# Sums of the attention stage kept three tiles to a PSUM bank, two groups at a time

### Which function is being tuned?

```python
def _L2_gnn_ref(x, edges, Wq, Wk, Wv, Wek, Wev, W_exp, W_out, edge_index):
    ...
    ex = jnp.exp(attn - mx[src])
    denom = jax.ops.segment_sum(ex, src, num_segments=n)
    attn = ex / denom[src]
    out_e = attn[:, :, None] * (v + ev)
    agg = jax.ops.segment_sum(out_e, src, num_segments=n)
    out = (v_nodes - agg).reshape(n, EH * HD) @ W_out
    return out
...
h = jnp.maximum(_layernorm(x, axis=-1), 0.0)
x = x + _L2_gnn_ref(h, edge_attr_128, L2_gnn_Wq, L2_gnn_Wk, L2_gnn_Wv, L2_gnn_Wek, L2_gnn_Wev, L2_gnn_W_exp, L2_gnn_W_out, edge_index)
```

### Which lines change?

`p_sum` is laid out anew: two whole groups, each in three banks of PSUM with three tiles of 136 numbers to a bank (the last bank of a group holds two). It takes six banks where it took four. The group's place goes by the buffer number `h`. TensorE waits once in a group, for all adds of the group two back. It signals `summed` three times a group, at each bank's end, and those who wait for it count in threes; VectorE waits for it three times among its eight adds in place of two.

```diff
--- before.py
+++ after.py
@@ -1689,10 +1689,15 @@
     vv, expT = s.sb("vv", [P, L, G, D]), s.sb("expT", [G * H, L, P])
     wv = s.sb("wv", [P, 2, G, W])
     hot = s.sb("hot", [P, 2, G, P])
-    p_ex, p_sum = s.ps("p_ex", [P, 2, 512]), s.ps("p_sum", [P, 2, 4, 256])
+    p_ex, p_sum = s.ps("p_ex", [P, 2, 512]), s.ps("p_sum", [P, 2, 3, 512])
     landed = [s.sem(f"landed{q}") for q in range(L)]
     t_ready, ex_ready, wv_ready, hot_ready, summed, added, tick, cleared = (
         s.sem(n) for n in ("t", "ex", "wv", "hot", "summed", "added", "tick", "cleared"))
+
+    def at(h, j):
+
+        return p_sum[:, h, j // 3, j % 3 * W:(j % 3 + 1) * W]
+
     with nc.Block() as block:
         @block.sync
         def _(sp):
@@ -1725,12 +1730,12 @@
                 for h in range(2):
                     g = i * 2 + h
                     act.wait_ge(t_ready, g + 1)
-                    act.wait_ge(summed, 2 * g + 2)
+                    act.wait_ge(summed, 3 * g + 3)
                     nc.scalar.copy(wv[:, h, :, D:W], p_ex[:, h, 0:G * H].rearrange("p (j h) -> p j h", h=H)).then_inc(ex_ready, 1)
 
         @block.vector
         def _(dve):
-            dve.sem_inc(added, G)
+            dve.sem_inc(added, 2 * G)
             nc.vector.memset(K.sums[:], 0.0).then_inc(cleared, 1)
             dve.wait_ge(cleared, 1)
 
@@ -1743,15 +1748,15 @@
 
                 blk = load_values(nc, DVE, K.srt_blk[0:1, bass.ds(g * G, G)], NB)
                 if not last:
-                    dve.wait_ge(summed, 2 * g + 4)
+                    dve.wait_ge(summed, 3 * g + 6)
                     dve.sem_inc(tick, 1)
                     one_hots(g + 1, 1 - h)
                 for j in range(G):
-                    if j % 4 == 0:
-                        dve.wait_ge(summed, 2 * g + j // 4 + 5)
-                    dve.wait_ge(added, (g + 1) * G + j)
+                    if j % 3 == 0:
+                        dve.wait_ge(summed, 3 * g + j // 3 + 7)
+                    dve.wait_ge(added, (g + 2) * G + j)
                     node = K.sums[:, bass.ds(blk[j], 1), :].rearrange("p a f -> p (a f)")
-                    nc.vector.tensor_tensor(out=node, in0=node, in1=p_sum[:, j // 4, j % 4, 0:W], op=ALU.add).then_inc(added, 1)
+                    nc.vector.tensor_tensor(out=node, in0=node, in1=at(h, j), op=ALU.add).then_inc(added, 1)
 
             one_hots(0, 0)
             with nc.vector.Fori(0, NG2 // 2 - 1) as i:
@@ -1762,7 +1767,7 @@
 
         @block.tensor
         def _(pe):
-            pe.sem_inc(summed, 4)
+            pe.sem_inc(summed, 6)
 
             def turn(g, q, loads):
 
@@ -1774,11 +1779,11 @@
 
                 pe.wait_ge(wv_ready, g + 1)
                 pe.wait_ge(hot_ready, g + 1)
-                for c in range(2):
-                    pe.wait_ge(added, g * G + 4 * c + 4)
-                    for j in range(4 * c, 4 * c + 4):
-                        mm = nc.tensor.matmul(p_sum[:, c, j % 4, 0:W], hot[:, h, j, :], wv[:, h, j, :], start=True, stop=True)
-                    mm.then_inc(summed, 1)
+                pe.wait_ge(added, (g + 1) * G)
+                for j in range(G):
+                    mm = nc.tensor.matmul(at(h, j), hot[:, h, j, :], wv[:, h, j, :], start=True, stop=True)
+                    if j in (2, 5, G - 1):
+                        mm.then_inc(summed, 1)
 
             turn(0, 0, 1)
             with nc.tensor.Fori(0, NG2 // L - 1) as i:
```

### What did one profiled run look like?

One profiled execution on the slowest core, in us unless ns is written; L12 is line 12 of the kernel. 1 busy time (PEld: TensorE's weight loads), 2 busy tenths in 40 slices (PEclk: granted clock), 3 DMA queues, 4 the chain that ended last, 5 costly groups with the idle time before them and its releaser, 6 DMA issues. The chain is left out here.

```text
span 7254.3 us, 118644 instructions
## 1 busy us (share of the span) xinstructions
PE 4763.6 (66%) x26591; PEld 3939.0 (54%) x26592; DVE 3859.0 (53%) x11994; ACT 1450.8 (20%) x3346; POOL 3637.7 (50%) x3791
## 2 busy tenths in 40 slices
PE   6668777777787972333334898888227674666666
PEld 4546666666665752333333676766216664566565
DVE  7835555555556924333335555555266665444443
ACT  6624444444441011000002111111000001111111
POOL 0035555555553104777771677777213332777773
PEclk9856677767767955556566888888656665655657
DMA  2024444444444401222221788888923332222221
GB/s 68 1 73 133 131 133 136 131 131 133 136 129 98 102 16 51 52 52 52 52 52 40 222 240 238 238 238 238 110 66 101 100 97 56 59 59 59 59 59 44
DMA packets 792143, 758.99 MB, mean 105 GB/s; under 512 B 228247, under 2 KB 658041, under 8 KB 791977
## 3 DMA queue, kind: packets, MB, share of 16 engines
q1 hardware_dynamic: 644600, 440.67, 23.3%
q0 software_dynamic: 138544, 314.22, 15.2%
q10 hardware_dynamic: 8960, 3.68, 0.2%
HBM read 581.35 MB, written 176.88 MB: 105 GB/s over the span
## 5 line engine op out<-in xcount | busy, mean ns | idle before, releaser
L1142 POOL DMA_INDIRECT sum_rows<-table,sum_idx x1664 | 1573.9, 946 | 867.7 <-issue 515.7
L877 POOL DMA_INDIRECT by_src<-edges_rows,edges_pos x832 | 903.6, 1086 | 818.5 <-issue 508.9
L1396 POOL DMA_INDIRECT edges_kv<-kv,edges_idx x896 | 850.0, 949 | 466.7 <-issue 269.1
L1179 DVE TENSOR_TENSOR a_acc<-a_acc,sum_p_sum 128x128 f32 x1664 | 476.5, 286 | 759.1 <-PE sum_p_sum L1215 754.9
L1215 PE MATMUL sum_p_sum<-sum_hot,sum_rows 128*128 128x128 f32 x1664 | 387.5, 427 | 678.7 <-DMA sum_rows<-table,sum_idx 678.7
L1215 PEld LDWEIGHTS sum_p_sum<-sum_hot,sum_rows 128*128 128x128 f32 x1664 | 359.8, 328 | 706.5 <-issue 706.5
L1215 PE MATMUL sum_p_sum<-sum_hot,sum_msg 128*128 128x128 f32 x1664 | 384.5, 425 | 381.2 <-ACT sum_msg L1227 381.2
L681 PE MATMUL edges_p_first<-edges_place,edges_src_lo_hotT 128*128 128x49 f32 x1664 | 355.3, 380 | 366.1 <-DVEq L809 359.3
L1215 PEld LDWEIGHTS sum_p_sum<-sum_hot,sum_msg 128*128 128x128 f32 x1664 | 359.4, 328 | 403.1 <-issue 403.1
L681 PEld LDWEIGHTS edges_p_first<-edges_place,edges_src_lo_hotT 128*128 128x128 f32 x1664 | 325.3, 291 | 390.9 <-DVEq L809 374.2
L1489 DVE TENSOR_TENSOR edges_kv<-edges_kv,edges_p_e 128x512 f32<-128x512 f32 x448 | 294.3, 683 | 442.1 <-DMA edges_kv<-kv,edges_idx 311.6
(11 more groups left out here) (351 smaller groups left out, 9209.7 us busy)
## 6 DMA issues: line engine op xcount, KB each, us to landing
edges_attr<-by_src SPq DMA_DIRECT2D x112, 512.0 KB
v<-edges_kv SPq DMA_DIRECT2D x112, 512.0 KB, 4.0
sum_vv<-v SPq DMA_DIRECT2D x112, 512.0 KB, 3.9
edges_attr<-in_attr128T SPq DMA_DIRECT2D x104, 512.0 KB
edges_src_b<-in_src_row SPq DMA_DIRECT2D x104, 512.0 KB
sum_rows<-by_src SPq DMA_DIRECT2D x112, 264.0 KB, 3.0
edges_src_b<-rel SPq DMA_DIRECT2D x112, 256.0 KB
edges_dst_b<-dst SPq DMA_DIRECT2D x104, 256.0 KB
```

The costliest lines, as they stand in the source:

```text
L877: nc.gpsimd.indirect_dma_start(Dr.by_src0, bass.IndirectOffsetOnAxis(pos[:, h, j:j + 1], 0), rows[:, h, j, :], None).then_inc(scattered[h] ...
L1142: nc.gpsimd.indirect_dma_start(rows[:, h, j, :], None, Dr.table, bass.IndirectOffsetOnAxis(idx[:, h, j:j + 1], 0)).then_inc(fetched[h], 16)
L1179: nc.vector.tensor_tensor(out=window, in0=window, in1=p_sum[:, j // 4, j % 4, :], op=ALU.add).then_inc(added, 1)
L1396: nc.gpsimd.indirect_dma_start(kv[:, q, j, :], None, Dr.kv, bass.IndirectOffsetOnAxis(idx[:, q, j:j + 1], 0)).then_inc(fetched[q], 16)
```

### What were the times without the change?

| what | value |
|---|---|
| time, median of 3 runs | 7266.87 us (7256.5 to 7274.62) |
| the profiled execution's own time | 7255.52 us |
| its span | 7254.3 us |
| first and last products of this stage (L1780) | 5385.8 to 6000.6 us |
| L1780 PE MATMUL, busy and mean of one | 402.9 us, 403 ns, x1792 |
| L1754 DVE adds, busy and mean of one | 264.2 us, 295 ns, x896 |
| L1719 POOL products, busy and mean of one | 219.2 us, 1957 ns, x112 |
| granted TensorE clock, stretches of this stage | 0.62 to 0.69 |
| TensorE busy, 5650 to 5750 us | 69.34 us |
| VectorE busy, 5650 to 5750 us | 63.39 us |
| GpSimd busy, 5650 to 5750 us | 35.26 us |

### What happened to the run time?

The edit hardly moved the run time (+0.12%).

The changed kernel takes 7271.79 us (median of 32 runs, 7258.66 to 7283.96) against 7262.13 us for the kernel before (32 runs, 7253.54 to 7276.97): a ratio of 1.0012, with a 95% interval of 1.0007 to 1.0018. It is slower by 9.7 us, about 0.13%.

A forecast was written before the change was run, and what follows sets the result against it. VectorE alone was taken to fill the stage's 5.5 us cycle over 112 groups; 0 us for the removed wait and +10 us for one-hots held by GpSimd gave 7277 us, range 7255 to 7325.

The forecast's parts named there:

- within 0.3%: Outcome class for the whole kernel's time, given chance 0.62, beside faster 0.06 and slower 0.32.
- The wait that the change removes saves nothing: TensorE's wait for four adds: products start about 1.6 us earlier without it, but it is off the path, 0 us.
- the loads of eight block numbers into registers: VectorE's gaps before one-hots, 0.87 and 1.19 us, read as register loads left alone; if TensorE's, up to 69 us would go.
- The main cause of the slowdown: At the high clock, GpSimd's product runs from 3.2 to 5.1 us after the one-hots' end and holds the next one-hots.
- 22 groups at the high clock: Some 20% of 112 groups, from TensorE's mean of 403 ns between 434 and 279; one-hots held 0.85 us, 19 us in all.
- the clock turns within groups: Reason for counting only half of the 19 us of held one-hots, giving +10 us.
- The strongest way to slower: GpSimd gets in before the one-hots in nearly every group, costing 1.1 us each, 123 us, for 7390 us.
- at the low clock the one-hots were first: At TensorE's low clock, VectorE's one-hots go ahead of GpSimd's product by 0.1 to 0.4 us and lose nothing.

### Why was the prediction right, and where it was not?

The prediction was 7277 us with a range of 7255 to 7325 and 0.62 on "within 0.3%"; the time was 7271.79 us, 9.7 us more than before, where 10 us more was forecast.

- **The wait that the change removes saves nothing: right.** The prediction held that TensorE's wait for the last group's adds is off the path. VectorE alone fills the cycle of about 5.5 us: one-hots 1.23 us, eight adds 3.36 us, and gaps of 0.87 and 1.18 us in turn before the next one-hots. With TensorE's products made early and GpSimd kept out of the way, the stage took 617.0 us against 619.9 us before, so freeing TensorE from the adds of the last group was worth under 3 us, and 2.0 us of these are one-hots at the stage's start that GpSimd held before and not then. The profile names TensorE as the cause of many of these gaps, and that was rightly disbelieved: behind a group at the high clock, where TensorE's products ended at 5714.63 us, the one-hots began only at 5716.70, after the same gap of 1.17 us. The prediction read the gaps as the loads of eight block numbers into registers. No run took the loads away, but the trace of the kernel before shows them: the view of the line that reads the numbers, L65, on VectorE, 5375 to 6010 us (ns min/median/max, first and last start), has one load record per group, with a median of 0.60 us. One lies wholly or in part in each gap before the one-hots, which begin 0.16 to 0.36 us behind its end; no more than that is left for a wait for TensorE.

```profile
L65 DVEq TENSOR_LOAD <-k_srt_blk x112: 594/599/642, 5384.1 to 5999.5; - x112
```

- **The main cause of the slowdown: right, and shown.** TensorE's products start about 1.3 us earlier. TensorE's clock has two levels: at the low one a group's products take 4.0 us, at the high one now 2.1 us. So at the high clock GpSimd's product, which follows their end by 0.7 us, starts before the next one-hots, and VectorE stands until GpSimd is done. The one-hots took 160.1 us in all where they took 139.3, and that makes up the stage's 18.9 us (638.8 against 619.9). Holding GpSimd until the first add after the one-hots took the one-hots to 137.3 us and the time from 7265.64 to 7245.72 us (the kernel before, run beside them, took 7258.19 us). Holding it until the seventh add made the two meet in every group: one-hots 196.6 us, 7300.16 us. The adds, one operand of which is in PSUM, had a mean of 294 or 295 ns in every one of these kernels.

- **The rule behind it.** The Trainium skill's page "SBUF — State Buffer", section "Who interferes with whom", says that a VectorE instruction with two SBUF inputs contends with a GpSimd instruction that reads SBUF, and one with at most one SBUF input doesn't. The traces agree: one-hots, with both inputs in SBUF, 1.64 and 2.96 us for 1.23 under a GpSimd product, adds from PSUM unchanged. Its section "SBUF: two separate sides" says that whichever starts first has the ports for the whole instruction. The traces agree here too: with GpSimd 0.05 us ahead the one-hots took 2.96 us, with the one-hots 0.26 us ahead (5711.03 and 5711.29) GpSimd took 2.76 us for 1.93 and the one-hots 1.23. The one that waits ends some 0.15 us sooner than its plain length after the other's end: GpSimd's product that ended at 5717.26 let the one-hots end at 5718.34, 1.08 us later.

- **The size: three terms off, and they offset each other with help from outside the stage.** Forecast were 22 groups at the high clock, from TensorE's mean of 403 ns in the kernel before, each holding the one-hots 0.85 us: 19 us, halved to 10 because "the clock turns within groups". Measured were 36 groups, about one in three, with holds mostly of 0.40 or 0.72 us (mean 0.58): 20.8 us. The number of groups and the halving were taken from how the clock went in the kernel before. There 38 groups began at the high clock (the first eight records in 1.2 us), but only 7 kept it to their end, with a pause of 0.56 us in their middle; the changed kernel has no such pause, 37 groups began so, and 36 of them kept it, 2.1 us in all; that the pause makes the difference wasn't tested by itself. So the halving was wrong, and 22 was too low. The hold came out a third smaller: at the high clock GpSimd ends 5.0 us after the last one-hots (5.1 were forecast), and 0.15 us of the held one-hots is not lost. The stage grew by 18.9 us, not 10. The time grew by only 9.7 us because some 9 us went away outside the stage, which no run here explains. So that the total came within 1 us is luck; the mechanism is not.

- **What the prediction left out.** It named only the first of the old kernel's two waits in a group. The second, for all adds of the last group ahead of the last four tiles, is what kept the old kernel safe: it stops TensorE in the middle of a group at the high clock (8 records in 1.19 us, then idle until 1.75 us after the first began), so that the products end 0.07 us or more after the next one-hots begin, and GpSimd begins no sooner than 0.78 us after them. With the first wait alone back, the kernel took 7289.64 us, with one-hots of up to 2.98 us; with both back in the new layout, the stage took 618.4 us and the kernel 7250.46 us, so the layout and the third signal cost nothing. The strongest way to slower, GpSimd first in nearly every group for 123 us, didn't come: at the low clock the one-hots were first, as forecast.

### What carries over to other kernels?

A wait that is off the critical path can still be what keeps two engines apart: before removing it, follow who comes earlier afterwards, at both levels of TensorE's clock, and look whether GpSimd then starts in front of a VectorE instruction with both inputs in SBUF. When VectorE is the limit, give GpSimd's product an explicit wait for the start of the VectorE work that it doesn't disturb (here the adds from PSUM); this one wait was worth 20 us, more than the change cost. The kernel then stood at 0.9985 of the kernel before (0.9976 to 0.9995), but its stage was only 2.9 us shorter; the rest of that gain lies outside the stage and isn't explained. And compare the stage's own length in the traces, which repeated to 0.2 us, beside the times, whose runs spread over 25 us.

### What was not expected of the hardware?

In the changed kernel TensorE's clock went with the groups in a regular pattern: for long stretches one group of three took 2.1 us and the other two 3.6 to 4.0 us, with the granted clock of the stage at 0.69 to 0.74 in place of 0.62 to 0.69 (0.5 is the low level, 1.2 GHz). These rows are windows of 100 us of the kernel after; columns: stretch, length, busy us (count) of PE, PEld, DVE, ACT and POOL, granted clock, DMA share, GB/s.

```profile
5450.00:5550.00 100.00, 63.55 (x306) 57.58 (x305) 64.08 (x160) 3.83 (x18) 39.28 (x18) 0.70 0.34 96
5650.00:5750.00 100.00, 60.39 (x296) 54.71 (x294) 64.98 (x157) 3.62 (x17) 40.23 (x18) 0.70 0.34 96
```

TensorE was less busy there (60 to 64 us of 100, for 69.34 us before in the second of them). The pattern goes with TensorE's waits and not with the layout: with both old waits put back in the new layout the granted clock of the stage was 0.62 to 0.67 and no group took 2.1 us. What came first, the longer idle time or the clock, wasn't tested. A faster TensorE here made the kernel slower as long as GpSimd was free to start, since almost only groups at the high clock brought GpSimd in front of the one-hots; with GpSimd held until the first add, 35 groups took 2.1 us and the kernel took 7245.72 us.
